# Mixture-of-experts rows weighted at the tiles' outputs and added to the residual by the indexed transfers

**Profiler page.** The page is one execution under the profiler, slowest core; times in us unless marked ns, Lnnn a source line. Parts: engine busy times, 40 slices in busy tenths (PEclk is TensorE's granted clock), DMA queues, the critical chain, the costliest instruction groups (busy, mean ns, idle before and its releaser), DMA issues.

```text
span 1030.4 us, 22111 instructions
## 1 busy us (share of the span) xinstructions
PE 785.1 (76%) x7596; PEld 567.6 (55%) x7597; DVE 723.0 (70%) x1567; ACT 488.0 (47%) x772; POOL 509.2 (49%) x485
## 2 busy tenths in 40 slices
PE   4277287799899999513878678686876799999995
PEld 3134165677777777301555445453544457678884
DVE  6985788755555555667788786787877566757774
ACT  4577754455555555422745354453554523224332
POOL 4767517566676663468565383644112332306631
PEclk9568559999999999755899586686878699999998
DMA  7164405475555559554222021111000001112210
GB/s 267 45 207 138 138 11 155 135 248 171 167 162 173 171 156 152 194 171 140 76 68 59 26 67 42 57 50 34 2 1 32 32 1 42 63 46 82 80 52 22
DMA packets 50871, 101.34 MB, mean 98 GB/s; under 512 B 8112, under 2 KB 30640, under 8 KB 50672
## 3 DMA queue, kind: packets, MB, share of 16 engines
q0 software_dynamic: 16416, 44.85, 16.3%
q1 hardware_dynamic: 34384, 55.52, 16.2%
HBM read 70.72 MB, written 29.62 MB: 97 GB/s over the span
## 4 chain that ended last, share of the span: by engine, by line
PE 52%; DVE 26%; issue 8%; POOL 6%; ACT 4%; DMA 2%; SPq 0%; DVEq 0%; ACTq 0%; POOLq 0%
PE ps L1966 13%; PE ps L1967 12%; PE ps L1968 12%; DVE X L1662 4%; PE ps L2092 3%; POOL HT L666 3%; PE ps L2117 3%; DVE ew_raw L1638 3%; DVE nm L1598 2%; PE ps L2260 2%; DVE shift L1677 1%; PE ps L2228 1%; DVE stats L1139 1%; PE ps L2250 1%; PE ps L2074 1%
## 5 line engine op out<-in xcount | busy, mean ns | idle before, releaser
L653 POOL DMA_INDIRECT HT<-h_rows,decs x160 | 157.1, 982 | 119.6 <-PE ps L2092 58.0
L666 POOL DMA_INDIRECT HT<-y_rows,slot_of x128 | 135.6, 1059 | 121.3 <-DVE X L1662 64.9
L1503 DVE SCALAR_TENSOR_TENSOR prod<-ps,act_s 128x256 f32<-128x256 f32 x80 | 33.9, 424 | 103.1 <-ACT act_s L939 102.9
L933 ACT ACTIVATE stage<-ps 128x1024 f16<-128x1024 f16 x80 | 81.7, 1022 | 43.5 <-PE ps L2092 41.7
L1966 PE MATMUL ps<-big,stage 128*128 x320 | 87.9, 275 | 0.2 <-issue 0.2
L1967 PE MATMUL ps<-big,stage 128*128 x320 | 87.7, 274 | 0.0
L1968 PE MATMUL ps<-big,stage 128*128 x320 | 87.7, 274 | 0.0
L1044 ACT ACTIVATE TM<-ps 128x768 f32<-128x768 f32 x64 | 51.6, 807 | 69.0 <-PE ps L2260 68.4
L1966 PE MATMUL ps<-big 128*128 128x256 f16 x240 | 69.6, 290 | 11.2 <-DVE big L1270 9.7
L1966 PE MATMUL ps<-big,H_hi 128*128 (+1 forms) x272 | 74.2, 273 | 4.0 <-DVE H_lo L1796 2.5
L1598 DVE TENSOR_REDUCE nm<-ps 128x4 f32<-128x768 f32 x64 | 60.9, 951 | 22.9 <-PE ps L2233 22.6
(11 more groups left out here) (413 smaller groups left out, 2487.1 us busy)
## 6 DMA issues: line engine op xcount, KB each, us to landing
y_rows<-HT SPq DMA_DIRECT2D x80, 256.0 KB
ew_raw<-in_wexp SPq DMA_DIRECT2D x14, 384.0 KB, 3.5
qa<-in_wexp SPq DMA_DIRECT2D x13, 384.0 KB, 3.4
TM<-in_wrest SPq DMA_DIRECT2D x9, 480.0 KB, 3.9
pc_raw<-in_wexp SPq DMA_DIRECT2D x7, 384.0 KB, 3.6
HT<-h_rows,decs POOLq DMA_INDIRECT x160
ew_raw<-in_wrest SPq DMA_DIRECT2D x5, 480.0 KB, 4.0
TM<-in_ctx SPq DMA_DIRECT2D x4, 512.0 KB, 8.6
```

Source lines behind the costliest of these rows:

```text
L653: nc.gpsimd.indirect_dma_start(out=G[:, s % BODY, 2 * D * j:2 * D * j + 2 * D], out_offset=None, in_=h_rows, in_offset=bass.IndirectOffset ...
L666: nc.gpsimd.indirect_dma_start(out=Z[:, (g // 2) * TOP_K + k, :], out_offset=None, in_=y_rows, in_offset=bass.IndirectOffsetOnAxis(ap=slot ...
L933: nc.scalar.activation(gT[:, q % 2, :], ps16[q % 2], ACT.Copy).then_inc(gt_done, 1)
```

**Old kernel.**

| | before |
|---|---|
| time, median of 3 runs | 1030.86 us (1029.36 to 1034.56) |
| profiled execution, its own time | 1032.15 us |
| its span | 1030.4 us |
| TensorE busy | 785.1 us (76%) |
| VectorE busy | 723.0 us (70%) |
| ScalarE busy | 488.0 us (47%) |
| GpSimd busy | 509.2 us (49%) |
| chain by engine | PE 52%, DVE 26%, issue 8%, POOL 6%, ACT 4%, DMA 2% |

**Task.**

```python
tki = jax.lax.top_k(masked, TOPK)[1]
tkw = jnp.take_along_axis(scores, tki, axis=1)
tkw = tkw / (tkw.sum(-1, keepdims=True) + 1e-20)
tkw = tkw * SCALE
combine = (jax.nn.one_hot(tki, E, dtype=tkw.dtype) * tkw[..., None]).sum(1)
g = jax.nn.silu(jnp.einsum('th,eih->tei', h, w_gate))
u = jnp.einsum('th,eih->tei', h, w_up)
routed = jnp.einsum('tei,ehi->th', g * u * combine[:, :, None], w_down)
...
x = x + jnp.tanh(g_xattn[0]) * _L0_xattn_ref(_layernorm(x, axis=-1), ctx_1024, ctx_1024)
x = x + jnp.tanh(g_ffn[0]) * _L0_ffn_ref(_layernorm(x, axis=-1), ...)
x = x + jnp.tanh(g_xattn[1]) * _L1_xattn_ref(_layernorm(x, axis=-1), ctx_1024, ctx_1024)
x = x + jnp.tanh(g_ffn[1]) * _L1_ffn_ref(_layernorm(x, axis=-1), ...)
```

**Change tried.** The normalised routing weights (w8 times tB) are stored beside the rows in h_rows, so each gathered row brings its 32 weights along. For each tile VectorE picks the weight of the tile's expert with a masked product and its sum (tile_weights), and multiplies it into the tile's output as it evicts it (tile_out). So y_rows holds weighted rows, and slot_weight is gone. The first batch's rows are still fetched into Z and added by VectorE, without a weight; for tiles 2 to 15 the indexed transfer adds the row to X (add_fetched), and each transfer of a tile waits until the one before it has landed. Tiles 2 and 3 take turns, then four tiles at a time. Row buffers grow from 512 to 576 half-precision numbers a row, and a buffer is refilled only after its weights were taken. VectorE's loop over the tiles is unrolled.

```diff
-        h_rows = nc.dram_tensor("h_rows", [TOK, 2 * D], F16, kind="Internal").ap()
+        HROW = 2 * D + 2 * E
+        h_rows = nc.dram_tensor("h_rows", [TOK, HROW // 2], I32, kind="Internal").ap()
...
+        def landed(t):
+
+            return 64 + 128 * (t // 4 - (0 if t % 4 >= 2 else 1))
...
+                if m == 22:
+                    sp.wait_ge(weights_ready, 1)
+                    sp.dma_start(h_rows[:, D:HROW // 2].rearrange("(c p) n -> p c n", c=NT),
+                                 w8.bitcast(I32).rearrange("p (c n) -> p c n", c=NT)).then_inc(w_stored, 16)
...
-            sp.wait_ge(weights_ready, 1)
+            sp.wait_ge(list_ready, 1)
+            sp.wait_ge(w_stored, 16)
             sp.dma_start(ctx_raw, ctxT_in).then_inc(ctxT_loaded, 16)
...
+            pool.wait_ge(w_stored, 16)
             for s in range(TPAIRS):
+                if s == 3:
+                    pool.wait_ge(raw_split[3], (NE - 4) // RAWS + 1)
+                    pool.wait_ge(raw_split[4], (NE - 5) // RAWS + 1)
                 if s >= BODY:
                     pool.wait_ge(g_turned, s - BODY + 1)
+                    pool.wait_ge(w_taken, s - BODY + 1)
...
+            def add_fetched(tiles, first, last):
+
+                for k in range(first, last):
+                    for t in tiles:
+                        pool.wait_ge(z_moved[t % 4], landed(t) + 16 * k)
+                        nc.gpsimd.indirect_dma_start(
+                            out=X[:, t, :], out_offset=None, in_=y_rows,
+                            in_offset=bass.IndirectOffsetOnAxis(ap=slot_of[:, t * TOP_K + k:t * TOP_K + k + 1], axis=0),
+                            compute_op=ALU.add).then_inc(z_moved[t % 4], 16)
...
             def attend(b, par):
-                if b + 3 < B:
-                    fetch(b + 3, 0)
-                    fetch(b + 3, 1)
+                fours = range(8 + 4 * (b // 2), 12 + 4 * (b // 2))
+                half = 4 * (b % 2)
+                if b < 4:
+                    add_fetched(fours, half, half + 2)
                 add_bias(b)
-                if b + 3 < B:
-                    fetch(b + 3, 2)
+                if b < 4:
+                    add_fetched(fours, half + 2, half + 3)
                 if b + 2 < B:
                     inverse_root(7 + b, 2 * b + 4, 2 * b + 6)
                     keys_lo(b + 2)
...
-                if b + 3 < B:
-                    fetch(b + 3, 3)
+                if b < 4:
+                    add_fetched(fours, half + 3, half + 4)
...
-            fetch(1, 0)
+            add_fetched((2, 3), 0, 2)
             inverse_root(5, 0, 2)
-            for g in range(1, 4):
-                fetch(1, g)
+            add_fetched((2, 3), 2, TOP_K)
             keys_lo(0)
             values_lo(0, 0)
-            fetch(2, 0)
-            fetch(2, 1)
+            add_fetched(range(4, 8), 0, 3)
             inverse_root(6, 2, 4)
-            fetch(2, 2)
-            fetch(2, 3)
+            add_fetched(range(4, 8), 3, 6)
             keys_lo(1)
+            add_fetched(range(4, 8), 6, TOP_K)
             for b in range(B):
                 attend(b, b % 2)
...
+                w_of = w8.rearrange("p (t e) -> p t e", e=E)
+                nc.vector.tensor_tensor(w_of, w_of, tB[:, :].unsqueeze(2).broadcast_to([P, NT, E]), ALU.mult)\
+                    .then_inc(weights_ready, 1)
...
+                nc.vector.tensor_copy(e_wide, ecol.unsqueeze(2).broadcast_to([P, 2, P])).then_inc(ecol_ready, 1)
...
+                step.inc(nc.vector.tensor_copy(tile_e[:, :], ps[:, 3, 0:TILES]))
+                step.wait()
                 dve.wait_ge(ones_used, NT)
                 nc.vector.tensor_copy(token_of, ps[:, 1, 0:TILES]).then_inc(list_ready, 1)
-
-            def slot_weight(k):
...
+            def tile_weights(s):
+
+                of_row = G[s % BODY].bitcast(F32).rearrange("p (j n) -> p j n", j=2)
+                since(dve, y_done, s - BODY + 1)
+                since(dve, w_taken, s - 1)
+                for j in range(2):
+                    at = 2 * (s % BODY) + j
+                    last = nc.vector.scalar_tensor_tensor(
+                        masked_w[:, (at % 4) * E:(at % 4) * E + E], expert_no[:, :], tile_e[:, 2 * s + j:2 * s + j + 1],
+                        of_row[:, j, D:D + E], ALU.is_equal, ALU.mult, accum_out=slot_w[:, at:at + 1])
+                last.then_inc(w_taken, 1)
+
             def tile_out(s, q, uses):
 
                 dve.wait_ge(dn_done, s + 1)
+                dve.wait_ge(w_taken, s + 1)
                 since(dve, y_stored[q % BODY], 16 * uses)
-                nc.vector.tensor_copy(Y[:, q % BODY, :], ps[:, 4 + q % 2, :]).then_inc(y_done, 1)
+                for j in range(2):
+                    at = 2 * (q % BODY) + j
+                    last = nc.vector.tensor_scalar(Y[:, q % BODY, j * D:j * D + D], ps[:, 4 + q % 2, j * D:j * D + D],
+                                                   slot_w[:, at:at + 1], None, ALU.mult)
+                last.then_inc(y_done, 1)
...
             def query_moments(b):
 
-                dve.wait_ge(z_added, 16 * b + 16)
+                if b:
+                    for t in (2 * b, 2 * b + 1):
+                        dve.wait_ge(z_moved[t % 4], landed(t) + 16 * TOP_K)
+                else:
+                    dve.wait_ge(z_added, 16)
...
-                    if n < 4 and within(b + 2):
-                        add_rows(b + 2, n)
...
-            nc.tensor.transpose(ps[0:1, 3, 0:P], ecol[:, 0:1], ident[:, 0:P])
-            nc.tensor.transpose(ps[0:1, 3, P:2 * P], ecol[:, 1:2], ident[:, 0:P]).then_inc(erow_turned, 1)
+            nc.tensor.matmul(ps[:, 3, 0:P], e_wide[:, 0, :], identh[:, :], start=True, stop=True)
+            nc.tensor.matmul(ps[:, 3, P:2 * P], e_wide[:, 1, :], identh[:, :], start=True, stop=True).then_inc(erow_turned, 1)
```

More of the change, by code:

```diff
@@ L171, in two_layers @@
         slot_of = sb("slot_of", [P, NT * TOP_K], I32)
-        weight_of = sb("weight_of", [P, NT, TOP_K])
+        tile_e = sb("tile_e", [P, TILES])
+        expert_no = sb("expert_no", [P, E])
+        slot_w = sb("slot_w", [P, 2 * BODY])
         tops = sb("tops", [P, NT, TOP_K])
@@ L245, in two_layers @@
         token_of, offs = lists[:, 0:TILES], lists[0:1, 256:256 + EPAD + TILES + 2]
-        G = HT[:, 0:BODY * 4 * D].rearrange("p (q n) -> p q n", q=BODY)
+        G = [HT[:, n * 2 * HROW:(n + 1) * 2 * HROW] for n in range(3)] + [flat(qa)[:, 0:2 * HROW]]
+        masked_w = flat(tops)
+        e_wide = g_room[:, 2, :].bitcast(F16).rearrange("p (g n) -> p g n", g=2)
         Y = HT[:, BODY * 4 * D:BODY * 8 * D].bitcast(F32).rearrange("p (q n) -> p q n", q=BODY)
@@ L347, in two_layers @@
         dn_done, y_done = sem("dn_done"), sem("y_done")
-        weights_ready = sem("weights_ready")
+        weights_ready, w_stored, w_taken = sem("weights_ready"), sem("w_stored"), sem("w_taken")
         z_moved, z_added = [sem(f"z_moved{n}") for n in range(4)], sem("z_added")
@@ L374, in two_layers @@
         BIASES, LIST_OUT = HOT + 1, HOT + 2
-        G_BASE, IN_BASE, ROWS_BASE = 32 * BODIES, 64 * B, 64
+        G_BASE, ROWS_BASE = 32 * BODIES, 64
+        def landed(t):
+            return 64 + 128 * (t // 4 - (0 if t % 4 >= 2 else 1))
+        IN_BASE = [landed(NT - 4 + n) + 128 for n in range(4)]
         GATES_AFTER, FIRST_UNITS = (3, 5), (5, 7)
@@ L469, in store_rows @@
                 sp.wait_ge(rows_lo_done, 2 * q + 2)
-                sp.dma_start(h_rows[4 * P * q:4 * P * q + 4 * P, :].rearrange("(c p) n -> p c n", c=4),
-                             H16[:, 4 * q:4 * q + 4, :]).then_inc(h_stored, 16)
+                sp.dma_start(h_rows[4 * P * q:4 * P * q + 4 * P, 0:D].rearrange("(c p) n -> p c n", c=4),
+                             H16[:, 4 * q:4 * q + 4, :].bitcast(I32)).then_inc(h_stored, 16)
             for m in range(RAWS, NE):
@@ L613, in list_constants @@
                 nc.gpsimd.memset(offs, 0)
+                nc.gpsimd.iota(expert_no[:, :], pattern=[[EW, E]], base=0, channel_multiplier=0,
+                               allow_small_or_imprecise_dtypes=True)
                 nc.gpsimd.memset(ones16, 1.0)
@@ L653, in _ @@
                     nc.gpsimd.indirect_dma_start(
-                        out=G[:, s % BODY, 2 * D * j:2 * D * j + 2 * D], out_offset=None, in_=h_rows,
+                        out=G[s % BODY][:, HROW * j:HROW * j + HROW].bitcast(I32), out_offset=None, in_=h_rows,
                         in_offset=bass.IndirectOffsetOnAxis(ap=token_of[:, a:a + 1], axis=0))\
@@ L658, in _, with fetch @@
                     head_selector()
[L660 to L664, removed]
+            def fetch(g):
+                t = g // 2
                 for k in range(4 * (g % 2), 4 * (g % 2) + 4):
                     nc.gpsimd.indirect_dma_start(
-                        out=Z[:, (g // 2) * TOP_K + k, :], out_offset=None, in_=y_rows,
+                        out=Z[:, t * TOP_K + k, :], out_offset=None, in_=y_rows,
```

(45 more changed lines are left out.)

**Outcome.** The kernel now needs 6.8% more time.

| | before | after |
|---|---|---|
| time, median of 5 runs | 1034.18 us | 1101.77 us |
| ratio | | 1.0679, 95% interval 1.0644 to 1.0715 |
| span of the profiled execution | 1030.4 us | 1113.0 us |

The change made the kernel slower by about 68 us.

The account below looks back on a forecast made before the run. In the attention stage VectorE and TensorE were taken to wait for each other in turn, the expert loop's extra work hidden behind TensorE. Terms -25 - 5 + 10 + 4 = -16 us gave 1015 us, range 998 to 1031.

Parts of the forecast that it names:

- The extra work in the expert loop, 0.5 us a step: Expert loop: two short masked products and a split copy on VectorE, 0.5 us more per step, should hide behind TensorE.
- 64 instead of 48 transfers ahead of the first batch: GpSimd before the first batch: 16 x 1.25 = 20 us more issue, about half replacing waits; with stalling rounds, 10 us lost.
- An adding transfer lands in 6 us: Strongest way to the other side: landing 6 us, not 2.8, costs 24 and 12 us more, about 1050 us; slower 0.12.
- rounds of four: Adding transfers, four tiles in turn: a round of 5.0 us outlasts one 2.8 us landing, so dependent additions should not stall.
- rounds of two: Adding transfers, two tiles in turn: expected to stall, counted within the 10 us loss.
- 25 us off for the batches: Attention stage, six batches: routed-row additions leave VectorE for 14 of 16 tiles, gaining 25 us.
- 5 us for the weight sums: Between 155 and 181 us: 17 VectorE operations of about 0.69 us go, worth about 5 us.
- 4 us for storing the weights: 2,048 short weight pieces in the queue bringing expert weights, plus one more copy before the list, may cost 4 us.

**Why the prediction was wrong.**

The forecast was a gain of 16 us, to 1015 us; the kernel became 68 us slower. Two losses make it up: row buffers that are given back too late, and adding transfers that hold GpSimd longer than plain ones. Runs separate them: with VectorE's additions put back the kernel took 1067.9 us instead of 1101.8, with only the weights taken a step earlier 1075.2 us, with both 1043.2 us.

- **The extra work in the expert loop, 0.5 us a step, "should be hidden behind TensorE": the step that failed first.** It priced VectorE's added busy time and not the buffer that its work holds. A row buffer used to be free as soon as TensorE had turned its rows; now it is also read by the weight products, which stood one step later in VectorE's order. Four buffers, at a step of about 3.2 us (250 us for 79 stores of outputs before), leave 12.7 us from turn to turn. The turn takes 0.6 us, the products end 7.5 us behind it in the median, the second gather starts about 2 us after that and lands in 3.2 us in the median, up to 9.0 us: 13.3 us in all, more than there is. TensorE waited 39.3 us for gathers where its matmuls had waited for none, and the stage went from 275 to 325 us in the profiled run of after and to 316 us in the run with the additions put back. Moving only the products into the step of the turn, where they end 4.0 us behind it (9.8 us in all), brought the stage to 291 us and TensorE's wait to 11.6 us. So the late release of the buffer is the cause of most of it, 27 us of the time by that run alone.
- **64 instead of 48 transfers ahead of the first batch, put at 10 us: the term that was mis-sized.** The stretch from the first fetch to the third batch's shift grew by 48.5 us. The forecast took the plain fetch's 0.95 us for the adding one; that one holds GpSimd 1.55 us and starts every 1.86 us. With 60 of them ahead of that shift this is 36 us, and with the same transfers writing instead of adding the stretch fell by 35 us, to 116.4 us. The rest, 14 us, fits the 16 further issues, near the 10 us forecast. Here GpSimd's order is the chain: its adding transfers are 51% of it from 475 to 630 us, while VectorE idles 17.9 and 22.1 us for the inverse roots behind them. The Trainium skill, "DMA: Bandwidth & Descriptors", section "SWDGE vs HWDGE vs iDMA", says that accumulation during a transfer can be had from GpSimd's path only; no run here tries another path, and all 112 stand in GpSimd's order.
- **"An adding transfer lands in 6 us", the way to the other side that was named: not what happened.** It lands in 3.8 us in the median, rounds of four never stalled, and all waits for the addition before come to 6.4 us, in the rounds of two that the forecast had expected to stall. The cost is in the issue, not in the landing.
- **25 us off for the batches, since VectorE no longer adds: right in direction, too large.** From the third to the eighth batch's shift the change gained 14.6 us, where the additions had held 21 us of the chain before; with the additions put back, without a weight, the same batches took 212.9 us, so the transfers are worth 11 us there. They pay for a quarter of what they cost ahead of it.
- **5 us for the weight sums: right in size, but not in this kernel.** VectorE's busy time between 155 and 181 us fell from 21.8 to 13.6 us and TensorE's rose by only 0.8 us; the row buffers took over as the limit at once. With the weights taken a step earlier and the additions put back, the first eight pairs took 21.4 us and not 26.6, so the sums were worth about 5 us.
- **4 us for storing the weights: nothing.** The first gather started at 149.9 us, before at 149.7 us.

With both causes removed the kernel stands 0.8% over before (1.0036 to 1.0119): what the weight sums give, the tiles lose again. With one plain eviction instead of two weighted ones, which leaves the weighting out, it is level with before. In the traces the second eviction costs about 0.1 us a pair, and TensorE still waits 11 to 13 us for gathers in either kernel, since the products still hold the buffer for about 4 us beyond the turn; how the last 8 us of the time divide between the two is not settled further.

**What to carry to other kernels.**

When a second reader is added to a buffer of a ring, count the time from the first reader's end to the second's, and on to the next landing, against the time that the ring leaves; not the reader's busy time. Here two products of 0.25 us cost 27 us by where they stood in their engine's order. GpSimd's waits for a free buffer are no sign by themselves (58.0 us before, at no cost); what counts is whether TensorE waits for the landing. Before moving an addition into a transfer, price the issue of the adding transfer on the engine that issues it, and look at what stands behind it in that engine's order; taking work off a busy engine is no gain while another one leads.

**What the runs showed of the hardware.**

An indexed transfer of 128 rows of 1 KB holds GpSimd 0.95 us when it writes and 1.55 us when it adds, and lands in 2.8 us (before) against 3.8 us (after), all in the median. Adding transfers also keep the DMA engines busier for fewer bytes. The queue of GpSimd's transfers (packets, MB, share of 16 engines) from 540 to 600 us, with 31 adding transfers issued:

```profile
q0 software_dynamic: 4305, 3.93, 47.0%
```

and in the run in which they write, with 39 issued:

```profile
q0 software_dynamic: 1852, 5.09, 28.9%
```

Per packet that is 0.9 KB with the addition and 2.7 KB without, small packets under 512 B counted in both.
